# Second factors of a feature-cross layer: fetched by SBUF transfers from features turned in float32, instead of selected by matmuls

## The chip, the cores and the metric

The kernel runs on one core of one Trainium2 chip. The metric is the device time of one execution in microseconds (us), on that core. Engines are named PE (TensorE matmuls), PEld (its weight loads), DVE (VectorE), ACT (ScalarE), POOL (GpSimd), SP (SyncE); SPq is SyncE's queue of issued transfers.

## The reference: what is computed

512 samples have 39 ids each; every id looks up a row of 16 floats in its table. Then come two layers of a compressed interaction network and a small tower:

```python
e = stack([tbl_f[ids[:, f]] for f in range(39)], axis=1)          # 512 x 39 x 16
for W in [W0, W1]:                                                 # 39*39 x 128, 39*128 x 128
    z = einsum('bmd,bnd->bdmn', X0, Xi)
    Xi = einsum('bdp,po->bod', z.reshape(B, D, M0 * mi), W)
    res.append(Xi)
h = concatenate([sum(concatenate(res, axis=1), axis=-1), dense_ctx], axis=1)   # 512 x 272
h = maximum(h @ W_top1 + b_top1, 0); h = maximum(h @ W_top2 + b_top2, 0)
y = h @ W_top3                                                     # 512 x 1
```

## The kernel before, in words

**Tiles, chunks, steps.** The 512 samples are four tiles of 128. A tile is four chunks of 32 samples, and a chunk has 32 x 16 = 512 columns (sample, dimension). Layer 1 uses that X0 and Xi are the same there: only 780 products of unordered feature pairs are needed, with the two weights of a pair added (`w0p` + `w0m`). 780 pairs make 7 steps of up to 128 rows (`PT` = 7) for each chunk: 16 chunks x 7 = 112 pair steps. A step s belongs to chunk i = s // 7.

**One step.** The first factor is `xa`, features in rows p % 39, columns of the chunk. The second factor comes from PE: `select(s)` (line 801) multiplies a 0/1 matrix `sel` with `xs`, the features split into three bfloat16 parts on 117 rows, into one of two PSUM banks `b_bank`. DVE multiplies both (line 629) into `z`. ACT rounds the product (`z_hi`, line 440), DVE takes the remainder (`z_lo`, line 643), and PE adds three matmuls for the step (lines 822 to 824, `layer1`, 5 steps behind). In two steps of each chunk of tiles 0 and 1, listed in `DIRECT`, the product isn't split and one float32 matmul does it (line 816). The seventh step holds only 12 pairs; its three combinations are packed into 96 rows and take one matmul (line 819). `xa` itself is made by a selection too: `fill_a` on PE (line 779), a copy on ACT (line 392).

**Features.** They are gathered to `feat` by indirect transfers of POOL, and for small tables looked up on PE: DVE compares ids with row numbers (`match`, line 544), PE multiplies (`look_up`, line 737), DVE sums the parts (`embed`, line 567). DVE splits the features in three parts (`rest_hi`, `rest_mid`, lines 520 and 527), PE turns them (`turn_x`, line 757, 16 bfloat16 turns a tile), ACT copies them to `xs` (line 383).

**Layer 2** of a chunk: ACT copies the result `xi` (line 456), PE turns it (line 831), ACT and DVE split it (`xit_hi`, `xit_lo`, lines 462 and 650). Meanwhile PE turns 40 rows of `xa` (line 788), ACT and DVE split that into `xt` (lines 400 and 657), and SyncE spreads `xt` over the block diagonal of `diag` with 8 transfers (line 355). PE then has four G blocks a chunk (`g_block`, lines 846 to 848, three matmuls into the single bank `g_bank`), each copied out by ACT (`take_g`, line 448). When a tile's 16 G blocks are there, `layer2` multiplies them with W1 (line 861), spread over later steps. The tower (lines 877, 879, 886, 896) ends the kernel: for three tiles between the last steps, for the fourth at the end.

**What sets the order.** Each engine has a program of its own, in which it walks the step number s and does what is due there. The places are counted in steps: a G block r of chunk i stands at s = 7i + 17, 19, 21 and 23 (`G_AT`), on PE and, behind the rounding of product s, on ACT. SyncE walks chunks. For chunk i it waits until `xt` is split, from chunk 2 on also until the four G blocks of chunk i - 2 are summed (`diag` has two halves), and issues 8 transfers:

```python
for i in range(CHUNKS):
    sp.wait_ge(*after(turn_taken, "xt", i, 0))
    if i >= 2:
        sp.wait_ge(g_summed, SUBS * (i - 1))
    for b in range(SB):
        sp.dma_start(diag[b * D:(b + 1) * D, i % 2, :, :, b, :] ...
```

The three pieces of W1 follow the transfers of chunks 0 to 2, the tower's weights those of chunk 3, the context those of chunk 6.

## Time and profile before

| | |
|---|---|
| median of 3 runs | 267.83 us (267.39 to 270.22) |
| profiled execution | 266.88 us |
| its span in the trace | 264.7 us |
| mean granted clock of TensorE | 0.955 |
| PE busy | 241.8 us, 91% |
| DVE busy | 190.1 us, 72% |
| ACT busy | 138.9 us, 52% |
| POOL busy | 126.9 us, 48% |

The span is the time between the first and the last instruction in the trace, and the execution takes a little more. Busy time of PE is modelled (a matmul's record overlaps the next), so the rate of matmuls is read from start to start. Issuing of transfers is not counted as busy; SyncE's issues stand in the timeline of its queue. "Idle before" names what released an engine that had been waiting.

### The profile page before, as it was taken

The numbers are of one execution on the slowest core, as the hardware profiler recorded it, in microseconds if no ns is written. First come the engines' busy times: TensorE is split into PE (matmuls) and PEld (weight loads), VectorE is DVE, ScalarE is ACT, GpSimd is POOL, SyncE is SP. The second block draws the span as 40 slices with busy tenths as digits, with TensorE's granted clock in tenths as the row PEclk, the third lists the DMA queues.
The fourth block names the chain that finished last, engine by engine and source line by source line (L and its number), as shares of the span: only waits on it lengthen the run. The fifth ranks groups of instructions, "written<-read, shape, count | busy, mean of one in ns | idle before, by whom it ended". The sixth has DMA issues, their size and how long they took to land.

```text
span 264.7 us, 4983 instructions
## 1 busy us (share of the span) xinstructions
PE 241.8 (91%) x1776; PEld 186.6 (70%) x1776; DVE 190.1 (72%) x324; ACT 138.9 (52%) x267; POOL 126.9 (48%) x188
## 2 busy tenths in 40 slices
PE   4656947598999999999999999999999999999996
PEld 4656845354577667678767778787777878876695
DVE  1389997989976999975779999659979876410001
ACT  4607222236547677465648667476757654353102
POOL 4778888878787788878787870000000000000000
PEclk9959775799999999999999999999999999999999
DMA  3661000153502644111211211010100101010000
GB/s 73 179 163 22 7 5 9 17 123 58 137 5 26 147 107 110 18 18 10 46 31 19 28 10 25 0 27 4 24 14 12 22 5 22 3 29 0 0 2 0
DMA packets 30962, 10.33 MB, mean 39 GB/s; under 512 B 21034, under 2 KB 30218, under 8 KB 30938
## 3 DMA queue, kind: packets, MB, share of 16 engines
q1 hardware_dynamic: 27674, 9.17, 15.4%
q0 software_dynamic: 3264, 0.84, 4.2%
q8 instruction: 14, 0.23, 0.4%
q14 instruction: 10, 0.08, 0.1%
HBM read 7.38 MB, written 0.00 MB: 28 GB/s over the span
## 4 chain that ended last, share of the span: by engine, by line
PE 77%; DVE 16%; DMA 3%; issue 2%; ACT 1%; SPq 0%; DVEq 0%; ACTq 0%
PE s_bank L861 14%; PE b_bank L801 9%; PE l_bank L822 7%; PE l_bank L824 7%; PE l_bank L823 7%; DVE w_sb L544 4%; PE l_bank L816 4%; PE g_bank L846 4%; PE g_bank L847 4%; PE g_bank L848 4%; DMA numbers<-row_numbers 3%; PE b_bank L886 3%; PE xi_bank L831 2%; DVE g L555 2%; PE turn_bank L788 2%; PE xi_bank L757 2%
## 5 line engine op out<-in xcount | busy, mean ns | idle before, releaser
L329 POOL DMA_INDIRECT feat<-tbl,ids_sb x102 | 112.2, 1100 | 30.5 <-POOL pad L327 22.2
L629 DVE TENSOR_TENSOR z<-xa,b_bank 128x512 f32<-128x512 f32 (+1 forms) x112 | 75.8, 681 | 27.4 <-PE b_bank L801 24.9
L440 ACT ACTIVATE z_hi<-z 128x512 fp32r<-128x512 f32 (+1 forms) x96 | 60.5, 630 | 25.5 <-DVE z L629 22.2
L643 DVE TENSOR_TENSOR z_lo<-z,z_hi 128x512 fp32r<-128x512 f32 x80 | 54.7, 685 | 0.0
L801 PE MATMUL b_bank<-xs,sel 117*128 117x512 bf16 (+1 forms) x112 | 44.7, 401 | 4.2 <-DVE z L629 4.0
L861 PE MATMUL s_bank<-g,w_sb 128*128 128x128 f32 x312 | 46.0, 277 | 0.0
L861 PEld LDWEIGHTS s_bank<-g,w_sb 128*128 128x128 f32 x312 | 41.9, 191 | 1.9 <-issue 1.2
L448 ACT ACTIVATE g<-g_bank 128x320 f32<-128x320 f32 x64 | 27.8, 435 | 27.3 <-PE g_bank L848 27.0
L822 PE MATMUL l_bank<-z_hi,w_hi 128*128 128x512 f32 x80 | 37.6, 470 | 0.0
L801 PEld LDWEIGHTS b_bank<-xs,sel 117*128 117x128 bf16 (+1 forms) x112 | 11.5, 102 | 30.6 <-issue 17.8
L824 PE MATMUL l_bank<-z_hi,w_lo 128*128 128x512 f32 x80 | 31.6, 395 | 0.0
L823 PE MATMUL l_bank<-z_lo,w_hi 128*128 128x512 f32 x80 | 31.4, 393 | 0.0
L846 PE MATMUL g_bank<-diag,xit_hi 128*128 128x320 f32 x64 | 30.9, 484 | 0.0
L847 PE MATMUL g_bank<-diag,xit_hi 128*128 128x320 f32 x64 | 19.9, 311 | 0.0
L848 PE MATMUL g_bank<-diag,xit_lo 128*128 128x320 f32 x64 | 19.7, 307 | 0.0
L824 PEld LDWEIGHTS l_bank<-z_hi,w_lo 128*128 128x128 f32 x80 | 15.0, 188 | 3.4
L650 DVE TENSOR_TENSOR xit_lo<-xi_bank,xit_hi 128x512 fp32r<-128x512 f32 x16 | 10.9, 683 | 7.9 <-ACT xit_hi L462 7.9
L816 PE MATMUL l_bank<-z,w0p 128*128 128x512 f32 x32 | 16.4, 592 | 0.0
L822 PEld LDWEIGHTS l_bank<-z_hi,w_hi 128*128 128x128 f32 x80 | 15.4, 192 | 0.9 <-issue 0.6
L823 PEld LDWEIGHTS l_bank<-z_lo,w_hi 128*128 128x128 f32 x80 | 15.4, 193 | 0.2
L846 PEld LDWEIGHTS g_bank<-diag,xit_hi 128*128 128x128 f32 x64 | 12.6, 196 | 3.7 <-issue 1.3
L327 POOL MEMSET pad<- 128x64 f32 x82 | 14.5, 177 | 0.1
(134 smaller groups left out, 337.8 us busy)
## 6 DMA issues: line engine op xcount, KB each, us to landing
diag<-xt SPq DMA_DIRECT2D x128, 20.0 KB
w_sb<-w SPq DMA_DIRECT2D x3, 832.0 KB, 5.5
feat<-tbl,ids_sb POOLq DMA_INDIRECT x102, 2.6
wt_sb<-wt SPq DMA_DIRECT2D x2, 512.0 KB
g<-small SPq DMA_DIRECT2D x1, 859.4 KB
g<-small SPq DMA_DIRECT2D x1, 500.0 KB
w0p<-w_pair SPq DMA_DIRECT2D x1, 448.0 KB, 12.8
w0m<-w_mirror SPq DMA_DIRECT2D x1, 448.0 KB, 15.4
```

What stands on the lines that cost most here:

```text
L329: nc.gpsimd.indirect_dma_start(feat[:, bt % 2, 0, n * D:(n + 1) * D], None, tables[order[n]], bass.IndirectOffsetOnAxis(ids_sb[:, bt, orde ...
L440: nc.scalar.activation(z_hi[0:rows, s % RING, :], z[0:rows, at, :], ACT.Copy).then_inc(rounded, 1)
L629: nc.vector.tensor_tensor(target, xa[0:rows, bt % 2, c * CB:(c + 1) * CB, :].rearrange("p b d -> p (b d)"), b_bank[s % B_RING][0:rows, :], ...
L643: nc.vector.tensor_sub(low[first:rows, s % RING, :], z[first:rows, SPLITS[s] % Z_RING, :], z_hi[first:rows, s % RING, :].bitcast(f32)).the ...
L801: nc.tensor.matmul(b_bank[s % B_RING][0:ROWS[t], :], sel[:, t, 0:ROWS[t]], columns(bt, c), start=True, stop=True).then_inc(selected, 1)
L822: nc.tensor.matmul(bank[:], w0_hi[:, t, :], z_hi[:, slot, :], start=t == 0, stop=False)
L823: nc.tensor.matmul(bank[:], w0_hi[:, t, :], z_lo[:, slot, :], start=False, stop=False)
L824: nc.tensor.matmul(bank[:], w0_lo[:, t, :], z_hi[:, slot, :], start=False, stop=False).then_inc(l1_used, 1)
L846: nc.tensor.matmul(o, y_hi, x_hi, start=True, stop=False)
L847: nc.tensor.matmul(o, y_hi, x_lo, start=False, stop=False)
L848: nc.tensor.matmul(o, y_lo, x_hi, start=False, stop=True).then_inc(g_summed, 1)
L861: last = nc.tensor.matmul(s2_bank[:, 0:P], w1_sb[:, order[m], :], g[:, bt % 2, m, :], start=m == 0, stop=m == F - 1)
```

## The change

- The selections, the fills, `sel`, `xs` and the split into three parts are gone. PE turns the features in float32 (`turn_x`, four times four turns a tile, in banks that held the selections; `turn_c`, 16 short ones, for chunk 0). ACT first copies the 39 features twice beside themselves (`widen`), so that a turn gives 117 rows: row r is feature r % 39. `xa` comes straight from the turns.
- Pairs are ordered by shift: step t holds up to three blocks of 39 rows, block j pairs feature n with n + k, k = 3t + j, k = 0 to 19. So a block's second factor is 39 successive rows of `xa`, from row k on. SyncE fetches it with one SBUF to SBUF transfer to `xb`, a ring of 8 steps: three transfers for a step, two for the seventh. `spread` is called 5 steps ahead.
- SyncE now walks steps. `spread(s + 5)` comes first, the diag transfers of chunk i at s = 7i + 3, with the waits they had; `diag` is laid out so that each has one run of 320 elements a row. W1 follows chunks 2 to 4, the tower's weights chunk 5, the context stays at chunk 6.
- The seventh step has 78 rows and three matmuls like the others. Two direct steps a chunk in tiles 0 and 1 stay where they are. Two more tables are looked up on PE for tiles 2 and 3 (10 instead of 8; a fourth group of matches and look-ups), spread over the first 14 steps. `pad`, which POOL clears between gathers, is 1 column wide instead of 64.

```diff
+BLOCKS = P // F
+SHIFTS = F // 2 + 1
+PT = -(-SHIFTS // BLOCKS)
+ROWS = [F * min(BLOCKS, SHIFTS - BLOCKS * t) for t in range(PT)]
+XP = BLOCKS * F
...
-B_RING = 2
+B_RING = 8
+B_LEAD = 5
 DIRECT = [[1, 4], [2, 5], [], []]
...
-LOOKS = [19, 19, 8, 8]
+LOOKS = [19, 19, 10, 10]
...
-REST_COLS = 64
+REST_COLS = 1
+W1_FROM = 2
...
+DIAG_AT = REST_XT + 1
...
+            def spread(s):
+
+                i, t = divmod(s, PT)
+                bt, c = divmod(i, CPT)
+                slot = s % B_RING
+                if s >= B_RING:
+                    sp.wait_ge(product, s - B_RING + 1)
+                if t == 0:
+                    features_there(sp, i)
+                for j in range(ROWS[t] // F):
+                    k = BLOCKS * t + j
+                    sp.dma_start(xb[j * F:(j + 1) * F, slot, :],
+                                 xa[k:k + F, bt % 2, c * CB:(c + 1) * CB, :].rearrange("p b d -> p (b d)")
+                                 ).then_inc(b_in[slot], 16)
+
+            for s in range(B_LEAD):
+                spread(s)
+            for s in range(LAST):
+                if s + B_LEAD < STEPS:
+                    spread(s + B_LEAD)
+                i = chunk_at(s, DIAG_AT)
+                if i is None:
+                    continue
...
                 sp.wait_ge(*after(turn_taken, "xt", i, 0))
                 if i >= 2:
                     sp.wait_ge(g_summed, SUBS * (i - 1))
                 for b in range(SB):
-                    sp.dma_start(diag[b * D:(b + 1) * D, i % 2, :, :, b, :].bitcast(f32),
-                                 xt[b * D:(b + 1) * D, i % 2, :, :, :].bitcast(f32)).then_inc(diag_in[i % 2], 16)
+                    sp.dma_start(diag[b * D:(b + 1) * D, i % 2, b, :, :, :].rearrange("p h s m -> p (h s m)").bitcast(f32),
+                                 xt[b * D:(b + 1) * D, i % 2, :, :, :].rearrange("p h s m -> p (h s m)").bitcast(f32)
+                                 ).then_inc(diag_in[i % 2], 16)
...
+            def widen(bt, k):
...
+                own, copies = (feat[:, bt % 2, n * F * D:(n + 1 if n == 0 else BLOCKS) * F * D] for n in range(2))
+                nc.scalar.activation(copies.rearrange("p (j c) -> p j c", c=F * D)[:, :, lo * D:hi * D],
+                                     own[:, lo * D:hi * D].unsqueeze(1).broadcast_to([P, BLOCKS - 1, (hi - lo) * D]),
+                                     ACT.Copy).then_inc(widened, 1)
...
-                dve.wait_ge(selected, s + 1)
+                    features_there(dve, i)
+                dve.wait_ge(b_in[s % B_RING], B_IN[s])
                 nc.vector.tensor_tensor(target,
                                         xa[0:rows, bt % 2, c * CB:(c + 1) * CB, :].rearrange("p b d -> p (b d)"),
-                                        b_bank[s % B_RING][0:rows, :], ALU.mult).then_inc(product, 1)
+                                        xb[0:rows, s % B_RING, :], ALU.mult).then_inc(product, 1)
...
+            def turn_x(bt, q):
+
+                turn_free("x", bt, q)
+                if bt and q == 0:
+                    pe.wait_ge(widened, len(groups[0]) + bt)
+                for d in range(XD):
+                    last = nc.tensor.transpose(turn_banks[2 + q % 2][0:XP, d * P:(d + 1) * P], turned(bt, q * XD + d), id32[:])
+                last.then_inc(turn_filled[2 + q % 2], 1)
...
-                elif t == PT - 1:
-                    nc.tensor.matmul(bank[:], w0_rest[:], z_hi[0:REST_ROWS, slot, :],
-                                     start=False, stop=True).then_inc(l1_used, 1)
                 else:
...
+                    nc.tensor.matmul(bank[:], w0_hi[0:rows, t, :], z_hi[0:rows, slot, :], start=t == 0, stop=False)
+                    nc.tensor.matmul(bank[:], w0_hi[0:rows, t, :], z_lo[0:rows, slot, :], start=False, stop=False)
+                    nc.tensor.matmul(bank[:], w0_lo[0:rows, t, :], z_hi[0:rows, slot, :],
+                                     start=False, stop=t == PT - 1).then_inc(l1_used, 1)
```

SyncE's program before, around the diag transfers of chunks 1 to 3 (`w_sb` is W1 on the chip):

```order
L355 DMA diag<-xt 16x8x40 [waits turn_taken0]
L355 DMA diag<-xt 16x8x40 x7
L366 DMA w_sb<-w 128x13x128
L355 DMA diag<-xt 16x8x40 [waits g_summed,turn_taken0]
L355 DMA diag<-xt 16x8x40 x7
L366 DMA w_sb<-w 128x13x128
L355 DMA diag<-xt 16x8x40 [waits g_summed,turn_taken0]
L355 DMA diag<-xt 16x8x40 x7
```

SyncE's program now, around the diag transfers of chunk 3 (the row before them is step 29, the first behind them step 30; `xb` is the ring of second factors):

```order
L355 DMA xb<-xa 39x512 [waits product]
L355 DMA xb<-xa 39x512
L355 DMA xb<-xa 39x512 [waits turn_taken3,turn_taken2,product]
L355 DMA xb<-xa 39x512 x2
L355 DMA xb<-xa 39x512 [waits product]
L355 DMA xb<-xa 39x512 x2
L374 DMA diag<-xt 16x320 [waits g_summed,turn_taken0]
L374 DMA diag<-xt 16x320 x7
L386 DMA w_sb<-w 128x13x128
L355 DMA xb<-xa 39x512 [waits product]
L355 DMA xb<-xa 39x512 x2
```

Before, only W1 and the next diag group stood behind the wait on `g_summed`; now the second factors of the steps to come do.

PE's program before, at step 23: the fourth G block of chunk 0 (`g_bank`), with the selection ahead of it (`b_bank`):

```order
L822 MATMUL l_bank<-z_hi,w_hi 128x512 [waits remainder]
L823 MATMUL l_bank<-z_lo,w_hi 128x512
L824 MATMUL l_bank<-z_hi,w_lo 128x512
L801 MATMUL b_bank<-xs,sel 128x512 [waits product]
L846 MATMUL g_bank<-diag,xit_hi 128x320 [waits g_copied]
L847 MATMUL g_bank<-diag,xit_hi 128x320
L848 MATMUL g_bank<-diag,xit_lo 128x320
L816 MATMUL l_bank<-z,w0p 128x512 [waits product]
```

The same place now:

```order
L806 MATMUL l_bank<-z_hi,w_hi 128x512 [waits remainder]
L807 MATMUL l_bank<-z_lo,w_hi 128x512
L808 MATMUL l_bank<-z_hi,w_lo 128x512
L830 MATMUL g_bank<-diag,xit_hi 128x320 [waits g_copied]
L831 MATMUL g_bank<-diag,xit_hi 128x320
L832 MATMUL g_bank<-diag,xit_lo 128x320
L803 MATMUL l_bank<-z,w0p 128x512 [waits product]
```

The selection is gone, and with it PE's wait on a product there; the G block still waits until ACT has copied the third one (`g_copied`).

## Rows read from the trace of the kernel before

**Rows 1.** The page, busy us (share of the span) x instructions of each engine.

```profile
PE 241.8 (91%) x1776; PEld 186.6 (70%) x1776; DVE 190.1 (72%) x324; ACT 138.9 (52%) x267; POOL 126.9 (48%) x188
```

**Rows 2.** Windows: stretch, length, busy per engine, granted clock, DMA share, GB/s.

```profile
120.00:160.00 40.00, 40.00 (x231) 30.52 (x231) 33.54 (x60) 25.67 (x52) 31.18 (x48) 1.00 0.18 25
160.00:220.00 60.00, 60.00 (x364) 47.70 (x364) 48.79 (x84) 38.81 (x76) 0.00 (x0) 1.00 0.09 14
15.00:17.00 2.00, 1.00 (x25) 1.00 (x26) 1.08 (x2) 0.00 (x0) 1.57 (x2) 0.50 0.94 229
34.00:37.00 3.00, 0.40 (x2) 0.43 (x3) 2.86 (x9) 0.14 (x1) 2.46 (x4) 0.99 0.08 6
37.00:40.00 3.00, 3.00 (x15) 2.82 (x15) 3.00 (x5) 0.39 (x1) 2.46 (x5) 0.50 0.07 6
```

**Rows 3.** Timeline of all engines around a fourth G block: start, us, instruction.

```profile
193.59 0.40 PE L823 MATMUL l_bank<-z_lo,w_hi 128*128 128x512 f32 x1
193.82 0.40 PE L824 MATMUL l_bank<-z_hi,w_lo 128*128 128x512 f32 x1
...
194.10 0.50 PE L846 MATMUL g_bank<-diag,xit_hi 128*128 128x320 f32 x1
...
194.93 0.44 ACT L448 ACTIVATE g<-g_bank 128x320 f32<-128x320 f32 x1 [0.93 <-PE g_bank L848]
194.97 0.58 SPq L355 DMA_DIRECT2D diag<-xt  x1
```

**Rows 4.** Waits: engine, line and releaser, us in total, times, longest.

```profile
SPq L353 <- PE g_bank L848: 88.6, 14, 15.2
```

**Rows 5.** Timeline of SyncE's queue: the first issues, and three later stretches.

```profile
2.09 0.30 SPq L340 DMA_DIRECT2D numbers<-row_numbers  x1
2.43 0.34 SPq L342 DMA_DIRECT2D g<-small  x1
2.81 0.36 SPq L343 DMA_DIRECT2D id<-ident  x1
3.21 2.27 SPq L344 DMA_DIRECT2D sel<-select  x1
...
87.30 0.59 SPq L366 DMA_DIRECT2D w_sb<-w  x1
...
130.25 0.41 SPq L361 DMA_DIRECT2D feat<-wt  x1
130.71 0.42 SPq L360 DMA_DIRECT2D feat<-dense_t  x1
...
135.28 5.11 SPq L355 DMA_DIRECT2D diag<-xt  x8
...
183.50 12.70 SPq L355 DMA_DIRECT2D diag<-xt  x10
```

**Rows 6.** Groups by line and shape: count, busy us, mean ns, idle before.

```profile
L629 DVE TENSOR_TENSOR z<-xa,b_bank 128x512 f32<-128x512 f32 x96 | 65.2, 682 | 27.3 <-PE b_bank L801 24.9 <-ACT xa L392 2.1
L440 ACT ACTIVATE z_hi<-z 128x512 fp32r<-128x512 f32 x80 | 50.4, 631 | 23.8 <-DVE z L629 20.8 <-PE l_bank L816 1.2 <-PE l_bank L824 0.6
L448 ACT ACTIVATE g<-g_bank 128x320 f32<-128x320 f32 x64 | 27.8, 435 | 27.3 <-PE g_bank L848 27.0
L757 PE MATMUL xi_bank<-id,feat 128*117 128x128 bf16 x32 | 7.0, 371 | 0.0
```

**Rows 7.** DMA issues: size each, median us from issue to landing.

```profile
w_sb<-w SPq DMA_DIRECT2D x3, 832.0 KB, 5.5
...
feat<-dense_t SPq DMA_DIRECT2D x3, 32.0 KB, 1.8
```

**Rows 8.** Timeline of DVE: the first product, and around the last one.

```profile
42.63 0.69 DVE L629 TENSOR_TENSOR z<-xa,b_bank 128x512 f32<-128x512 f32 x1 [1.40 <-ACT xa L392]
...
223.75 0.68 DVE L643 TENSOR_TENSOR z_lo<-z,z_hi 128x512 fp32r<-128x512 f32 x1
224.35 0.68 DVE L629 TENSOR_TENSOR z<-xa,b_bank 96x512 f32<-96x512 f32 x1
```

More of the change, by code:

```diff
@@ L90 @@
 CTX_ROWS = 96
-XJ = 2
+XQ = 4
+XD = D // XQ
 def direct(s):
@@ L100 @@
 DIRECT_STEPS = [s for s in range(STEPS) if direct(s)]
+B_IN = [sum(16 * ROWS[q % PT] // F for q in range(s % B_RING, s + 1, B_RING)) for s in range(STEPS)]
 def chunk_at(s, offset):
@@ L310, in after, with features_there @@
             return sems[k], n + 1
+        def features_there(engine, i):
+            bt, c = divmod(i, CPT)
+            if i == 0:
+                for k in range(2):
+                    engine.wait_ge(*after(turn_taken, "c", 0, k))
+            elif c == 0 or i == 1:
+                for q in (XQ - 2, XQ - 1):
+                    engine.wait_ge(*after(turn_taken, "x", bt, q))
         GATE = [0, 3 * P, B]
         MLP_MM = H1T + H2T + 1
-        mlp_bank = [*b_bank, l1_bank[0], s2_bank, *b_bank]
+        mlp_bank = [*x_bank, l1_bank[0], s2_bank, *x_bank]
         @block.gpsimd
@@ L426, in _ @@
             nc.scalar.activation(w0_hi[:], w0p[:], ACT.Copy).then_inc(w0_rounded, 1)
-            take_x(0, 0, signal=chunk0_taken)
-            take_a(0)
-            take_x(0, 0, first=CB)
+            for k in range(len(groups[0])):
+                widen(0, k)
+            take_c(0)
             def round_z(s):
@@ L762, in features_there @@
-            def features_there(i):
-                bt, c = divmod(i, CPT)
-                if i == 0:
-                    pe.wait_ge(chunk0_taken, XJ)
-                elif c == 0 or i == 1:
-                    for k in range(XJ):
-                        pe.wait_ge(*after(turn_taken, "x", bt, k))
-            def columns(bt, c):
-                return xs[:, bt % 2, c * CB:(c + 1) * CB, :].rearrange("p b d -> p (b d)")
-            def fill_a(i):
-                turn_free("a", i, 0)
-                features_there(i)
-                k = fill["a", i, 0][0]
-                nc.tensor.matmul(turn_banks[k][:], sel[:, PT, :], columns(i // CPT, i % CPT),
-                                 start=True, stop=True).then_inc(turn_filled[k], 1)
+                    pe.wait_ge(widened, len(groups[0]))
@@ new lines, in turn_c @@
+                half = D // 2
+                for d in range(half):
+                    last = nc.tensor.transpose(turn_banks[2 + k][0:XP, d * CB:(d + 1) * CB],
+                                               turned(0, k * half + d)[0:CB], id32[0:CB, 0:CB])
+                last.then_inc(turn_filled[2 + k], 1)
+            def turn_x(bt, q):
[5 more added lines that the diff above has]
+                last.then_inc(turn_filled[2 + q % 2], 1)
@@ L791, in turn_a @@
                 last.then_inc(turn_filled[fill["xt", i, 0][0]], 1)
-            def select(s):
-                i, t = divmod(s, PT)
-                bt, c = divmod(i, CPT)
-                if s >= B_RING:
-                    pe.wait_ge(product, s - B_RING + 1)
-                if t == 0:
-                    features_there(i)
-                nc.tensor.matmul(b_bank[s % B_RING][0:ROWS[t], :], sel[:, t, 0:ROWS[t]], columns(bt, c),
-                                 start=True, stop=True).then_inc(selected, 1)
             def layer1(s):
                 i, t = divmod(s, PT)
-                bank, slot = l1_bank[i % 2], s % RING
+                bank, slot, rows = l1_bank[i % 2], s % RING, ROWS[t]
                 if s == 0:
-                    pe.wait_ge(w0_split, 3)
+                    pe.wait_ge(w0_split, 1)
+                    pe.wait_ge(embedded, 4)
                 if direct(s):
@@ L905, in _ @@
             pe.wait_ge(table_rest, 2)
-            look_up(0, 0, look_blocks[0])
+            for c in range(look_blocks[0]):
+                look_up(0, c)
             for job in range(ids_done[1], len(ids_jobs)):
```

397 lines of the change are left out of this document (153 added, 244 removed).

## The prediction

> **What bounds the kernel now.** I first read busy time and TensorE's clock [rows 1], then the same by stretches [rows 2]. From 120 us to 220 us PE is busy without a gap at the 2.4 GHz level (granted clock 1.00), while VectorE (DVE) is busy 48.79 of 60 us between 160 and 220. So PE's throughput sets the pace there. In that stage a chunk, which is 7 pair steps, takes about 11.4 us (112 steps in 16 chunks; the fourth G block of two successive chunks, read through the diag transfers behind them, are at 183.50 and 194.97 us in [rows 3, 5]). Earlier, down to about 45 us, DVE and PE share the bound.
>
> Next I read what SyncE's queue (SPq) does. It has almost nothing to do and waits 88.6 us in all for G blocks [rows 4]. That wait is harmless now, because nothing but the diag transfers stands behind it. What one issue costs is in [rows 5]: simple two-dimensional transfers, behind one another, start at 130.25 and 130.71 us, 0.46 apart; the 128x128 identity has 0.40 to the next start, the small row numbers 0.34; eight diag transfers of three dimensions take 5.11, or 0.64 each. These rows decide the case.
>
> **What goes.** PE loses 112 selections and 16 fills, each a 512-column matmul. The rate is the start-to-start time of two 512-column matmuls in [rows 3], 193.59 to 193.82: 0.225 us with rounding. 128 x 0.225 = 28.8 us, all of it on the path from 60 us on. ScalarE loses 16 copies of xa. DVE loses 24 subtractions that split features; those for tile 0 stand ahead of the first product and go with four of five matches there.
>
> **What comes on the engines.** Each last step of a chunk has three 512-column matmuls instead of one: 16 x 2 x 0.225 = 7.2 us of PE. Turning in float32 keeps 64 turns, plus 16 short ones for chunk 0; before, 32 bfloat16 turns into one bank show 7.0 us busy [rows 6]. In float32 they could cost nothing more or twice that (0 to 14 us for all 64). Ten more matches and 40 short look-up matmuls lie in tile 0 (0 to 9 us of PE at the rate of a long one; I take 4, being short). ScalarE copies 1248 features wide per tile: by 0.631 for 512 columns [rows 6], 1.5 us each; it is busy 52% and hides them. If PE still set the pace the sum were -28.8 + 7.2 + 4 = about -18 us. I take the float32 turns at nothing, since PE will be idle as the next part shows.
>
> **What comes on SyncE.** 320 transfers of 39 rows by 2 KB, 20 a chunk, and still 8 diag transfers a chunk, now two-dimensional. Nearest rows: 0.40 and 0.46 a start; ends 0.34 (the row numbers) and 0.64 (a diag transfer of before). I take 0.45 for all. 28 x 0.45 = 12.6 us of queue time a chunk, already more than the 11.4 that a chunk takes now.
>
> It is worse, since order counts. The order shows that in chunk i SyncE first issues second factors up to step 7i+8, then waits for the fourth G block of chunk i-2, issues 8 diag transfers, and only then step 7i+9. PE does that G block at its step 7i+9, and only after ScalarE copied the third one out, which ScalarE does after rounding product 7i+7. So a loop closes once a chunk, from product 7i+7 to product 7i+14:
> - From the start of product 7i+7 to the end of the G block: multiply 0.68, rounding 0.63, copy of G 0.44 [rows 6], a G block 0.83 (194.10 to the copy's start 194.93, [rows 3]), 0.1 for hand-overs: 2.7 us.
> - Then 8 diag and 17 second-factor issues (3+3+3+3+2+3) until the last of step 7i+14 has begun: 24 x 0.45 = 10.8, and from that issue to landing 1.8 [rows 7].
> Sum 15.3 us a chunk. Where DVE has no direct steps (tiles 2 and 3) it is a little later: product 7i+9 can start at 2.7 + 10 x 0.45 + 1.8 = 9.0, then come five products, five remainders and the xit one at 0.60 start to start [rows 8], and 0.3: 6.9, in all 15.9. Even with issues for nothing the loop would be 2.7 + 1.8 + 6.9 = 11.4, as long as a chunk now; so what PE saves can't be had.
>
> The Trainium skill, page "DMA: Bandwidth & Descriptors", section "Issuing engines are not separate DMA queues", says that the time to initiate a transfer is usually small beside the transfer. By that rule the loop would keep only the transfers: 80 KB x 20 a chunk, and the change could win. The trace speaks against it here: a simple issue costs 0.46 us on its queue, while 80 KB at the 229 GB/s of 15 to 17 us [rows 2] are 0.35 us. The same page ("Why a DMA increments its semaphore by 16 and not by 1") says that the number of engines must divide the rows, 13 for 39; no row here shows it for this shape.
>
> The transfers themselves: 1.6 MB a chunk, 7.0 us at that 229 GB/s, against 15: hidden, but for what is queued ahead of them.
>
> **The sum.**
> - Start: the first product is at 42.6 [rows 8] now. Without split and matches the features turn earlier, but a transfer comes in between; I take the first issue at 40.5 (bounds 38 and 43). Up to product 21 SyncE issues 63 + 16 = 79 transfers: 40.5 + 78 x 0.45 + 1.8 + 1 for a wait on xt = 78.4.
> - Products 21 to 105: five loops of 15.3 and seven of 15.9 = 187.8.
> - In chunks 2, 3 and 4 a W1 piece is issued ahead of step 7i+9; it takes 5.5 us to land [rows 7] and step 7i+9 lands behind it, 2.5 late each: 7.5 (bounds 2 and 10). Chunk 5: 1 MB of tower weights, 4 (0 to 6). Chunk 6: six transfers, 6 x 0.45 = 2.7. Together 14; bounds 5 and 19.
> - From product 105 to the last, 111: 2.7 + 21 x 0.45 + 1.8 = 14.0.
> - Tail: now 264.7 - 224.35 = 40.4 [rows 8]. PE will have less backlog of steps there; 38 (36 to 41).
> Sum 78.4 + 187.8 + 14 + 14 + 38 = 332.2 of span. The profiled execution takes 2.2 us beside its span (266.88 against 264.7), and it lies 0.9 under the median shown: 332.2 + 2.2 = 334.4; on the median's footing 335. I forecast 333.
>
> TensorE's clock can add to it. PE was busy 0.40 of the 3 us from 34, and behind it the granted clock was 0.50, the 1.2 GHz level, against 0.99 before [rows 2]. Each loop leaves PE idle some 3 to 5 us. A G block at half clock costs 0.8 more, 12 loops 10 us: in the upper end, not in the sum.
>
> Bounds: issue at 0.34 gives loops of 2.7 + 24 x 0.34 + 1.8 = 12.7, which DVE stretches to 13.7 and 14.8; with a start to product 21 of 72 the sum is 309, and with the small terms at their low ends 298. Issue at 0.60 gives loops of 18.9 and 388. That is the price of three-dimensional transfers, which these are not, so I stop at 370.
>
> **Rivals.**
> 1. SyncE's rate alone bounds; the G wait costs nothing since PE runs ahead of DVE once the selections are gone. For it: PE's wait for product is off. Against: ScalarE's copy of G stands behind a rounding in its program. Then 440 issues x 0.45 = 198, 7 for weights: 40.5 + 198 + 7 + 1.8 + 38 + 2.2 = 288.
> 2. The other side, faster: PE relief comes through. SyncE would have to begin the next issue while one is running, so that 28 issues take under 6 us a chunk and the G block came before product 7i+6; the queue would decide from about 0.2 us an issue. Against: every row of [rows 5] has the next start after the end. Time 267.8 - 18 = about 250; with the loop at 11.4 us as above it is 265, no change.
> 3. The issues cost more than the simple rows: 0.60, as a W1 piece (0.59) and the diag transfers have it, or they queue up so that SyncE is held, as it was for 2.27 us by the selections' transfer of 117 rows [rows 5]. 388. Against: these are two-dimensional and short.
>
> **Chances.** Forecast loop 0.75; rival 1 0.10; rival 3 0.08; rival 2 0.07, of it 0.04 faster and 0.03 unchanged. A measurement here tells about 1% from no change. Slower by over 1%: 0.93. The range 298 to 370 leaves out rival 1 and 2 and the upper part of 3, under 2 in 10 in all.
>
> **What would show it.** Right: SPq busy most of the span and issues 0.45 apart; DVE's idle time before products released by xb transfers, one long idle (5 to 6 us) a chunk before product 7i+9; the diag issues directly behind a fourth G block; products 7i+7 some 15.5 us apart; PE busy under 75%. Wrong: second-factor issues under 0.3 us apart; no idle of DVE behind the diag group; a product spacing under 12 us.

## The result, and the profile after

The changed kernel takes 464.8 us (median of 10 runs, 463.8 to 467.2), against 267.9 us for the kernel before on the same chip (267.0 to 270.2). The ratio is 1.736 (95% interval 1.730 to 1.741). The forecast was 333 us with a range of 298 to 370: the direction and the mechanism came out, the size did not. The profiled execution has a span of 465.0 us, so all times below can be set against 332.2, the span that the prediction had summed up. Executions over 1.5% above the fastest of their kernel, which occur in one experiment below, are left out of its median and its ratio.

The page of the profile after, busy time and granted clock, which answers to [rows 1]:

```profile
PE 270.5 (58%) x1744; PEld 216.7 (47%) x1744; DVE 188.3 (40%) x308; ACT 136.5 (29%) x266; POOL 115.8 (25%) x180
PEclk9895675659596757659595859687867695878999
```

No engine is busy for more than 58% of the span, and DVE and ACT do the same busy time as before (188.3 against 190.1, 136.5 against 138.9). So no instruction of DVE or ACT became slow. PE's busy time rose from 241.8 although 112 selections are gone. The digits of the clock go with that: from about 35 us on the granted clock goes up and down between slices, where before it was 0.99 and 1.00 in the stretches from 53 us on. The same stretch as in [rows 2], of the kernel after (columns: stretch, length, busy time of PE, PEld, DVE, ACT, POOL, granted clock, DMA share, GB/s):

```profile
160.00:220.00 60.00, 29.42 (x124) 22.44 (x122) 18.02 (x29) 14.75 (x29) 0.00 (x0) 0.72 0.34 95
```

In 60 us DVE is busy 18.02 us where it was 48.79. That is the slowdown in one row. Who waits for whom stands in the page's groups, which answer to [rows 6]:

```profile
L644 DVE TENSOR_TENSOR z<-xa,xb 117x512 f32<-117x512 f32 (+1 forms) x112 | 77.3, 691 | 226.5 <-DMA xb<-xa 224.5
L326 POOL DMA_INDIRECT feat<-tbl,ids_sb x98 | 105.5, 1076 | 29.5 <-POOL pad L324 21.1
```

The product itself is as quick as before (mean 691 ns from SBUF, 681 ns with the second factor in PSUM). DVE was idle 226.5 us ahead of it, and 224.5 of that ended with the landing of a second factor. ACT waited 251.4 us for products, which is the same wait one engine on. The chain that ended last, by engine:

```profile
PE 32%; SPq 28%; DMA 16%; issue 9%; DVE 7%; POOL 5%; ACT 2%; DVEq 0%; ACTq 0%
```

SyncE's queue, which had little to do before, is 28% of the chain. What one issue costs is read from the line that issues second factors, L355, over the whole run (durations in ns, minimum, median, maximum):

```profile
L355 SPq DMA_DIRECT2D xb<-xa x320: 743/743/1675, 40.2 to 423.1; - x160
```

And the queue's timeline at two places, around the start and around chunk 12 (start, duration, what was issued; this answers to [rows 5]):

```profile
40.17 20.68 SPq L355 DMA_DIRECT2D xb<-xa  x26
60.96 5.02 SPq L374 DMA_DIRECT2D diag<-xt  x8
66.03 15.79 SPq L355 DMA_DIRECT2D xb<-xa  x20
81.86 4.99 SPq L374 DMA_DIRECT2D diag<-xt  x8
...
360.02 4.97 SPq L374 DMA_DIRECT2D diag<-xt  x8
365.04 5.57 SPq L355 DMA_DIRECT2D xb<-xa  x7
```

20 second factors take 15.79 us, 0.79 each from start to start with no wait between them. Eight diag transfers take 4.97 to 5.02, 0.62 each, against 5.11 before: two dimensions instead of three bought almost nothing. The prediction had put 0.45 on both. What SyncE's queue waited for, answering to [rows 4]:

```profile
SPq L372 <- PE g_bank L832: 49.1, 14, 7.3
```

The wait for G blocks is shorter than before (49.1 against 88.6 us), but now second factors stand behind it. One turn of the loop, in chunk 12, from DVE's, ACT's and PE's timelines:

```profile
357.21 0.69 DVE L644 TENSOR_TENSOR z<-xa,xb 117x512 f32<-117x512 f32 x1 [1.00 <-DMA xb<-xa]
358.47 0.42 ACT L482 ACTIVATE g<-g_bank 128x320 f32<-128x320 f32 x1
359.64 0.31 PE L832 MATMUL g_bank<-diag,xit_lo 128*128 128x320 f32 x1
369.26 0.69 DVE L644 TENSOR_TENSOR z<-xa,xb 117x512 f32<-117x512 f32 x1 [8.37 <-DMA xb<-xa]
```

Product 7i+7 starts at 357.21, ACT copies the third G block at 358.47, the fourth is done at 359.95 (359.64 + 0.31), and the first diag transfer is issued at 360.02: 2.8 us from the product. Then come the eight diag transfers, and step 7i+9 is first issued at 365.04. Its product starts at 369.26, with DVE idle 8.37 us. This is the loop of the prediction, place for place, at higher prices.

The four products that the sum was built on, answering to [rows 8]. They are the first one, product 21, product 105 and the last, 111. Product 21 also needed the landing of its second factors, though the row names another releaser; the sum of issues below ends at the same time:

```profile
44.52 0.69 DVE L644 TENSOR_TENSOR z<-xa,xb 117x512 f32<-117x512 f32 x1 [4.45 <-DMA xb<-xa]
...
102.45 0.69 DVE L644 TENSOR_TENSOR z<-xa,xb 117x512 f32<-117x512 f32 x1 [1.49 <-ACT z_hi L474]
...
403.15 0.69 DVE L644 TENSOR_TENSOR z<-xa,xb 117x512 f32<-117x512 f32 x1 [1.00 <-DMA xb<-xa]
...
425.58 0.69 DVE L644 TENSOR_TENSOR z<-xa,xb 78x512 f32<-78x512 f32 x1 [0.30 <-DMA xb<-xa]
```

### The profile page after: what moved, and what is told of

It is laid out like the page before. It is cut to its first block, busy times and chain, and to the rows that moved or that the text cites. A ratio compares the mean times of both kernels' runs of the same rounds, so it can differ in the third digit from the quotient of the medians.

```text
span 465.0 us, 5198 instructions
## 1 busy us (share of the span) xinstructions
PE 270.5 (58%) x1744; PEld 216.7 (47%) x1744; DVE 188.3 (40%) x308; ACT 136.5 (29%) x266; POOL 115.8 (25%) x180
## 4 chain that ended last, share of the span: by engine, by line
PE 32%; SPq 28%; DMA 16%; issue 9%; DVE 7%; POOL 5%; ACT 2%; DVEq 0%; ACTq 0%
DMA xb<-xa 15%; SPq L374 14%; SPq L355 12%; PE s_bank L845 6%; POOL feat L326 5%; DVE z L644 4%; PE l_bank L806 3%; PE l_bank L807 3%; PE l_bank L808 3%; PE g_bank L830 3%; PE x_bank L775 3%; PE g_bank L832 2%; PE g_bank L831 2%; PE l_bank L803 2%; PE x_bank L870 2%
## 5 line engine op out<-in xcount | busy, mean ns | idle before, releaser
L644 DVE TENSOR_TENSOR z<-xa,xb 117x512 f32<-117x512 f32 (+1 forms) x112 | 77.3, 691 | 226.5 <-DMA xb<-xa 224.5
L474 ACT ACTIVATE z_hi<-z 117x512 fp32r<-117x512 f32 (+1 forms) x96 | 60.6, 631 | 251.6 <-DVE z L644 251.4
L326 POOL DMA_INDIRECT feat<-tbl,ids_sb x98 | 105.5, 1076 | 29.5 <-POOL pad L324 21.1
L655 DVE TENSOR_TENSOR z_lo<-z,z_hi 117x512 fp32r<-117x512 f32 (+1 forms) x96 | 65.5, 683 | 0.0
L806 PE MATMUL l_bank<-z_hi,w_hi 117*128 117x512 f32 (+1 forms) x96 | 53.5, 558 | 0.0
L807 PE MATMUL l_bank<-z_lo,w_hi 117*128 117x512 f32 (+1 forms) x96 | 44.7, 466 | 0.0
L808 PE MATMUL l_bank<-z_hi,w_lo 117*128 117x512 f32 (+1 forms) x96 | 44.2, 461 | 0.0
L808 PEld LDWEIGHTS l_bank<-z_hi,w_lo 117*128 117x128 f32 (+1 forms) x96 | 22.3, 233 | 5.8
L806 PEld LDWEIGHTS l_bank<-z_hi,w_hi 117*128 117x128 f32 (+1 forms) x96 | 22.7, 236 | 0.9 <-issue 0.2
L807 PEld LDWEIGHTS l_bank<-z_lo,w_hi 117*128 117x128 f32 (+1 forms) x96 | 22.8, 237 | 0.6 <-issue 0.2
L775 PE MATMUL x_bank<-id,feat 128*117 128x128 f32 x64 | 16.3, 401 | 10.6 <-ACT feat L444 6.6
L803 PE MATMUL l_bank<-z,w0p 117*128 117x512 f32 x32 | 21.3, 757 | 0.0
L831 PEld LDWEIGHTS g_bank<-diag,xit_hi 128*128 128x128 f32 x64 | 15.3, 239 | 2.2 <-issue 0.2
```

What stands on the lines that cost most here:

```text
L326: nc.gpsimd.indirect_dma_start(feat[:, bt % 2, n * D:(n + 1) * D], None, tables[order[n]], bass.IndirectOffsetOnAxis(ids_sb[:, bt, order[n ...
L474: nc.scalar.activation(z_hi[0:rows, s % RING, :], z[0:rows, at, :], ACT.Copy).then_inc(rounded, 1)
L644: nc.vector.tensor_tensor(target, xa[0:rows, bt % 2, c * CB:(c + 1) * CB, :].rearrange("p b d -> p (b d)"), xb[0:rows, s % B_RING, :], ALU ...
L655: nc.vector.tensor_sub(z_lo[0:rows, s % RING, :], z[0:rows, SPLITS[s] % Z_RING, :], z_hi[0:rows, s % RING, :].bitcast(f32)).then_inc(remai ...
L806: nc.tensor.matmul(bank[:], w0_hi[0:rows, t, :], z_hi[0:rows, slot, :], start=t == 0, stop=False)
L807: nc.tensor.matmul(bank[:], w0_hi[0:rows, t, :], z_lo[0:rows, slot, :], start=False, stop=False)
```

## The experiments

The theory after the result: SyncE's queue sets the pace, by the price of its issues (0.79 and 0.62 us) and, on top, by the loop through the G block. The rivals: that the order costs most and the price little; that the transfers, not their issues, are slow; and, for what the change would bring with the queue out of the way, that PE's relief of 18 us is there to be had.

### What one issue costs: 25 transfers in the idle end of the kernel before

SyncE issues groups of transfers to tiles that are no longer in use, and waits for them before the output. `src` is `xa` in SBUF, `mem` is W1 in HBM; the numbers are rows and columns.

```diff
+            for lo in (0, 39, 78):
+                shot(0, lo, 39, 512, src)
+            for lo in (0, 16, 32):
+                shot(1, lo, 16, 512, src)
+            for lo in (0, 39, 78):
+                shot(2, lo, 39, 512, mem)
...
```

> The kernel before, with 25 transfers issued by SyncE at its idle end (after the last layer-1 matmul) into buffers no longer used; nothing of the result changes. In the changed kernel a second-factor transfer takes 0.74 us on the queue and 0.79 to the next start, against 0.42 and 0.46 for the 16x512 transfers from HBM that I priced it by. Theory A, the source: an issue from SBUF to SBUF costs more than one from HBM; then 16x512 and 39x512 from HBM take 0.42 and the same two from SBUF 0.6 to 0.75. Theory B, the number of rows: it goes with 39 rows (an odd number, or more rows for a smaller number of engines), from either source; then 39x512 takes 0.74 from both, 16, 32 and 128 rows 0.42 to 0.6. Theory C, bytes: 39x64 takes less than 39x512, and 128x512 most of all.

266.3 us (one run, so only the issues are read from it, not the time). One issue of each kind on SyncE's queue: from SBUF 39 and 16 rows of 2 KB, from HBM 39 and 16 rows, from SBUF 13 and 32 rows, 39 rows of 256 bytes, 117 and 128 rows of 2 KB:

```profile
237.78 0.74 SPq L384 DMA_DIRECT2D z<-xa  x1
239.18 0.58 SPq L384 DMA_DIRECT2D z<-xa  x1
241.05 0.36 SPq L384 DMA_DIRECT2D z<-w  x1
242.26 0.42 SPq L384 DMA_DIRECT2D z<-w  x1
244.88 0.74 SPq L384 DMA_DIRECT2D feat<-xa  x1
246.26 0.59 SPq L384 DMA_DIRECT2D feat<-xa  x1
249.19 0.74 SPq L384 DMA_DIRECT2D feat<-xa  x1
250.78 0.77 SPq L384 DMA_DIRECT2D xs<-xa  x1
252.20 0.60 SPq L384 DMA_DIRECT2D w0m<-xa  x1
```

From HBM an issue is 0.36 to 0.42 us, from SBUF 0.58 to 0.77. Among those from SBUF, 16, 32 and 128 rows cost 0.58 to 0.60; 13, 39 and 117 rows cost 0.74 to 0.77. Bytes don't matter: 39 rows of 256 bytes cost as much as 39 rows of 2 KB, and 128 rows less than 39. So the price was not a matter of size, and for the diag transfers hardly one of dimensions (0.64 against 0.62). It goes with where the source lies, plus a second part for these row counts. From HBM only two-dimensional transfers were tried; a three-dimensional W1 piece has 0.59 in [rows 5], so there the shape may count. The prediction had priced it from rows whose source was HBM.

The Trainium skill ("DMA: Bandwidth & Descriptors", section "Why a DMA increments its semaphore by 16 and not by 1") gives for 39, 13 and 117 rows 13 engines and for 16, 32 and 128 rows 16. The dear group here is the one with 13, but the page ties no issue time to it, and from HBM 39 rows were the cheaper ones (0.36 against 0.42). Why an SBUF source costs more was not found.

### The changed kernel with the diag transfers six steps later

They move behind the issues of steps up to 7i+14, so that no second factor waits for the fourth G block. The W1 pieces, the tower's weights and the context, which follow the diag transfers, move with them. Nothing else changes.

```diff
-DIAG_AT = REST_XT + 1
+DIAG_AT = REST_XT + 7
```

> The changed kernel with its diag transfers six steps later in SyncE's program (s = 7i + 9 instead of 7i + 3), so that second factors up to step 7i + 14 are issued ahead of the wait on the G blocks. Loop theory: the wait leaves the path from product 7i+7 to 7i+14 and only the rate of issues is left, 20 x 0.79 + 8 x 0.62 = 20.8 us a chunk against 22.9 to 24 measured; 14 chunks, so 25 to 45 us less, about 430. Rival, rate alone already binds: no change (465). Rival, transfers or their landing bind: no change either.

420.1 us (418.9 to 421.7), ratio 1.569 (1.556 to 1.582). SyncE's queue around two chunks:

```profile
292.75 4.98 SPq L374 DMA_DIRECT2D diag<-xt  x8
297.78 15.79 SPq L355 DMA_DIRECT2D xb<-xa  x20
313.67 4.97 SPq L374 DMA_DIRECT2D diag<-xt  x8
```

There is next to no gap left (SyncE waits 2.1 us for G blocks in all, against 49.1): one chunk is 20 x 0.79 + 8 x 0.62 = 20.8 us, and it measures 20.92. The longest wait of DVE fell from 15.8 to 9.4 us. So the order of the queue is worth 45 us of the slowdown, and the issue rate alone leaves 420.

### The changed kernel with second factors fetched 7 steps ahead

```diff
-B_LEAD = 5
+B_LEAD = 7
```

> The changed kernel with second factors issued 7 steps ahead instead of 5 (the ring has 8 slots); diag transfers where the change has them. Loop theory: SyncE now waits for the fourth G block with step 7i+10 issued, so only steps 7i+11 to 7i+14 (11 transfers) are left behind it before product 7i+14: 2.8 + 8 x 0.62 + 10 x 0.79 + 2.65 = 18.3, under the rate of 20.8. So the rate decides, 21.2 us a chunk, and the time is that of the late diag transfers, 420 to 430. Rival, lead does nothing since issues alone set the pace: then the late diag transfers gained by something else, and this stays at 465.

431.6 us (429.7 to 435.1), ratio 1.611 (1.603 to 1.619). From one diag group to the next:

```profile
336.29 6.05 SPq L374 DMA_DIRECT2D diag<-xt  x8
342.39 15.79 SPq L355 DMA_DIRECT2D xb<-xa  x20
358.28 1.81 SPq L374 DMA_DIRECT2D diag<-xt  x3
```

Here the loop is opened by a longer lead instead of a later place. It is 21.99 us from one diag group to the next in these rows, of which the first group's eight issues take 1.1 more than the 4.97 of others; the group before it lies 20.91 away (315.38 to 336.29). SyncE's wait for G blocks falls from 49.1 to 15.2 us, in four chunks only, so a little of the loop is left, and the time is just above the 420 to 430 expected. Two edits that have only the loop in common take 33 and 45 us away; that settles the loop.

### Transfers of 32 rows instead of 39

Seven rows of each block of second factors are left out (they stay zero), so the rows count 32 and the price of an issue falls by its second part. The diag transfers stand where the change put them.

```diff
-                    sp.dma_start(xb[j * F:(j + 1) * F, slot, :],
-                                 xa[k:k + F, bt % 2, c * CB:(c + 1) * CB, :]...
+                    sp.dma_start(xb[j * F:j * F + 32, slot, :],
+                                 xa[k:k + 32, bt % 2, c * CB:(c + 1) * CB, :]...
```

> The changed kernel with transfers of 32 rows instead of 39 (seven rows of each block keep zeros, which a memset writes at the start: part of the second factors is left out, so the output is not the reference's). Diag transfers where the change has them. Issue theory with the table of the probe (0.62 to the next start at 32 rows from SBUF, 0.79 at 39): 16 x 0.17 = 2.7 us less in the loop and 20 x 0.17 = 3.4 in the rate, 14 chunks: 38 to 54 us less than 465, 411 to 427. Rival, bytes: 18% fewer bytes, the issue cost the same: no change.

439.5 us (439.3 to 440.3), ratio 1.642 (1.633 to 1.650). 20 issues in a row:

```profile
229.89 12.63 SPq L356 DMA_DIRECT2D xb<-xa  x20
```

0.63 each from start to start, as the single ones above promised, and the whole falls by 25 us. So the price of an issue moves the time, but by less than the expectation had it. The loop's own count gives 23.05 - 16 x 0.16 = 20.5 us a chunk. The shortest distance between two diag groups is 20.8 us (337.16 to 357.92), the most are 21.3 to 24.9. What takes the place of the issues is seen in chunk 8, from the timelines of DVE, ACT, PE and SyncE's queue:

```profile
242.10 0.69 DVE L647 TENSOR_TENSOR z<-xa,xb 117x512 f32<-117x512 f32 x1 [0.53 <-DMA xb<-xa]
```

```profile
244.84 0.42 ACT L484 ACTIVATE g<-g_bank 128x320 f32<-128x320 f32 x1
...
245.54 0.71 PE L848 MATMUL s_bank<-g,w_sb 128*128 128x128 f32 x4
...
246.79 0.31 PE L833 MATMUL g_bank<-diag,xit_hi 128*128 128x320 f32 x1
```

```profile
247.48 3.04 SPq L376 DMA_DIRECT2D diag<-xt  x5
```

From product 7i+7 to the first diag issue it is 5.4 us, against 2.8 in chunk 12 of the changed kernel. The copy of the third G block starts 2.74 us after the product instead of 1.26, since ACT rounds that product only at 244.31, behind the split of layer 2's input and, in this chunk, of the context. From that copy to the diag issue it is 2.64 us instead of 1.55: PE has turns, layer-2 and layer-1 work of its own ahead of the fourth G block. SyncE's wait for G blocks is 71.0 us in all, against 49.1. When the queue's part of the loop shrinks, the other engines' part grows.

### A third of the second factors issued by ScalarE

On top of the later diag transfers, ScalarE issues the third block of each step, behind its work for the step three before.

```diff
-                for j in range(ROWS[t] // F):
+                for j in range(2):
...
+                act.dma_start(xb[2 * F:3 * F, slot, :], ...).then_inc(b_in[slot], 16)
...
+                if s + 3 < STEPS:
+                    spread_third(s + 3)
```

> The changed kernel with late diag transfers (s = 7i + 9), and the third block of each step (6 of 20 transfers a chunk) issued by ScalarE, three steps ahead, the other 14 by SyncE. Rate theory: SyncE needs 14 x 0.79 + 8 x 0.62 = 16.0 us a chunk instead of 20.8, ScalarE gets 4.7 us of issues a chunk; 16 chunks x 4.8 = 75 us less than the 420 of late diag transfers, about 345. Rival, the transfers themselves or their landing bind (the same bytes on the same engines): no change, 415 to 420.

355.6 us (354.7 to 355.8), ratio 1.327 (1.320 to 1.334): 64 us less than with the later diag transfers alone, for the same transfers, landings and bytes. SyncE's queue over one chunk:

```profile
226.70 5.18 SPq L374 DMA_DIRECT2D diag<-xt  x8
231.92 12.64 SPq L355 DMA_DIRECT2D xb<-xa  x14
244.66 5.47 SPq L374 DMA_DIRECT2D diag<-xt  x8
```

DVE's wait for second factors falls to 107.0 us in all. If the transfers had been the limit, this run could not have been faster; it is the issues. ScalarE's take 0.79 us each (median; 96 of them). A chunk by SyncE's issues alone is 14 x 0.79 + 8 x 0.62 = 16.0 us, and here it is 17.96. In that chunk 1.5 us are a wait of SyncE's queue for a copy of `xa`. In all it waits 12.0 us for products to free a slot of the ring and 4.2 us for a G block, and eight diag issues take 5.2 to 6.3 us beside ScalarE's issues, against 4.97. Together these are more than the 10.6 us that are missing to the expected 345; which of them count, no run shows.

### No second factors at all

What is the change worth with the queue out of the way? This kernel issues no second factor and multiplies `xa` by itself: the second factor is left out. All other work stays.

```diff
-                for j in range(ROWS[t] // F):
+                for j in range(0):
...
-                dve.wait_ge(b_in[s % B_RING], B_IN[s])
...
-                                        xb[0:rows, s % B_RING, :], ALU.mult).then_inc(product, 1)
+                                        xa[0:rows, bt % 2, c * CB:(c + 1) * CB, :]..., ALU.mult).then_inc(product, 1)
```

> The changed kernel without its 320 second-factor transfers: the product multiplies xa with itself, so the second factor is left out and the output is not the reference's; all else stays, the diag transfers too. It prices what the change takes off PE and DVE when SyncE costs nothing. My sum of the first part said 18 us less than before (about 250). Loop theory: nothing of the loop is left, 245 to 258. If the other parts of the change (float32 turns, the widening, seventh steps of three matmuls, the later first product) cost what the 465 us show, it stays far over 268.

290.2 us (287.9 to 291.5), ratio 1.083 (1.073 to 1.093), slower than before with the queue empty. That was not expected. Three rows show where it went, two waits and the gathers' group, then the gathers' timeline and one row of DVE's:

```profile
PE x_bank L774 <- ACT feat L444: 29.3, 3, 16.1
...
ACT feat L444 <- DMA feat<-tbl,ids_sb: 15.1, 1, 15.1
```

```profile
L326 POOL DMA_INDIRECT feat<-tbl,ids_sb x98 | 146.1, 1490 | 29.4 <-POOL pad L324 21.1 <-issue 5.8 <-DMA ids_sb<-ids 2.5
```

```profile
93.08 5.22 POOL L326 DMA_INDIRECT feat<-tbl,ids_sb  x1 [0.27 <-POOL pad L324]
...
98.69 0.94 POOL L326 DMA_INDIRECT feat<-tbl,ids_sb  x1 [0.27 <-POOL pad L324]
...
100.02 6.46 POOL L326 DMA_INDIRECT feat<-tbl,ids_sb  x1 [0.27 <-POOL pad L324]
```

```profile
97.46 0.69 DVE L661 TENSOR_TENSOR xit_lo<-xi_bank,xit_hi 128x512 fp32r<-128x512 f32 x1
```

A gather takes 1490 ns in the mean here, against 1100 before and 1076 in the changed kernel, whose DVE is mostly idle. The median is only 1030; single ones take 5 to 7.8 us. PE then waits for features. The gather from 93.08 to 98.30 spans eight DVE instructions with both operands in SBUF, products and remainders back to back from 92.59 on, and it ends just behind the first one that reads PSUM, `xit_lo` above. So does the longest: 7.79 us from 162.19, with `xit_lo` at 169.08 (an `xt` that read PSUM at 162.83 didn't end it). Nor is every gather held: the one at 98.69 takes 0.94 us beside a remainder and a product. The new theory: an unbroken stream of DVE instructions with both operands in SBUF holds POOL's gathers up. Remainders alone don't, it seems: they read SBUF twice in the kernel before too, but there products that read PSUM stand between them, and the median gather takes 953 ns.

### The same without the gathers of tiles 2 and 3

```diff
-                    for n in range(max(lo, LOOKS[bt]), hi):
+                    for n in range(max(lo, LOOKS[bt]), hi if bt < 2 else 0):
```

> The changed kernel without its 320 second-factor transfers (the product multiplies xa with itself) and without the gathers of tiles 2 and 3 (they keep the rows of tiles 0 and 1 where nothing is looked up), so both are left out of the result. Gather theory: in the run without transfers the slowed gathers set the end (287 us of span); without them PE and DVE set it: 250 to 262, which is what the relief of PE would be worth. Rival, gathers were only incidental and the float32 turns, widening and longer seventh steps cost the time: 280 to 290 as before.

258.7 us (10 runs, 257.5 to 266.1, of which four are left out of the median), ratio 0.969 (0.965 to 0.973). So the gathers were what bound the kernel above: 31 us went with them. What is left, 8 to 9 us under the kernel before, is about what PE's relief is worth here, less than the 18 us that the prediction put on it; this kernel leaves work out, so its time is no version's.

### The kernel before with both factors in SBUF

The selections are still made on PE and waited for, but the product reads `xa` twice, so that the only change is where the second factor lies, and the right one is left out.

```diff
-                                        b_bank[s % B_RING][0:rows, :], ALU.mult).then_inc(product, 1)
+                                        xa[0:rows, bt % 2, c * CB:(c + 1) * CB, :]..., ALU.mult).then_inc(product, 1)
```

> The kernel before, whose product multiplies xa with itself from SBUF instead of with the selection in PSUM; the selections are still made and waited for, so the second factor is left out of the result and nothing else changes. Gather theory: with both factors in SBUF, DVE holds POOL up; a gather's mean rises from 1.10 us to about 1.49 as in the run without transfers, 102 gathers end 30 to 40 us later than 158 us, and the last tile waits for them: 275 to 295. Rival, the slower gathers of the run without transfers come from something else of the change (one-column pad, widening, turns): gathers stay at 1.10 and the time at 267.

273.7 us (273.4 to 274.2), ratio 1.023 (1.017 to 1.028). The gathers' group:

```profile
L329 POOL DMA_INDIRECT feat<-tbl,ids_sb x102 | 120.7, 1184 | 30.5 <-POOL pad L327 22.2 <-issue 5.8 <-DMA ids_sb<-ids 2.5
```

DVE then waits for tile 2's gathers, a wait of 5.04 us that the kernel before doesn't have:

```profile
119.40 0.29 DVE L520 TENSOR_TENSOR feat<-feat 128x128 f32<-128x128 f32 x1 [5.04 <-DMA feat<-tbl,ids_sb]
```

With one operand moved from PSUM to SBUF and nothing else, a gather goes from 1100 to 1184 ns and the kernel is 6 us slower. The effect is real, but it is about a fifth of what the kernel without second factors showed, and the time lies under the 275 to 295 expected. What makes up the rest is open. It isn't only that DVE ran ahead there: its product 42 starts at 104.98 us, against 104.81 here and 104.74 in the kernel before, and by then it already has eight gathers of over 1.6 us from 54 us on, against two here.

The Trainium skill ("SBUF — State Buffer", section "SBUF: two separate sides") says that VectorE and GpSimd share a port pair that one instruction holds whole, also a VectorE instruction with two SBUF inputs, against a GpSimd one that reads SBUF. The runs agree that the two engines meet. By the rule a gather would be held to the end of one such instruction, 0.69 us; the 5.22 us above span eight of them. That one gather loses to several in a row would fit, but no run shows it.

### Part of the change alone, on the kernel before

If an issue is dear, a few transfers a chunk may still pay, where SyncE is idle. One step of each chunk (shifts 17 to 19) gets its second factor by three transfers, issued a chunk ahead; the other 663 pairs stay with the selections.

```diff
+TX = 3
+SHIFTED = (17, 18, 19)
...
+            spread(0)
...
+                if i + 1 < CHUNKS:
+                    spread(i + 1)
...
+                if t == TX:
+                    return
```

> The kernel before, with one of the seven steps of a chunk (the fourth, pairs of shifts 17 to 19, 117 rows) taken from three SyncE transfers, one chunk ahead; the other six stay selections, the seventh holds 23 pairs in 128 rows. PE loses 16 selections, 16 x 0.225 = 3.6 us where it sets the pace; SyncE issues 3 x 0.79 + 8 x 0.64 = 7.5 us a chunk, under the 11.4 of a chunk, and waits for G blocks with a chunk of lead. Issue theory: 264 us, 1.3% faster. Rival, transfers from SBUF disturb DVE's or PE's reads, or come late: no change or slower.

271.4 us (270.9 to 273.7), ratio 1.015 (1.008 to 1.022). DVE's waits for second factors, and SyncE's queue around the longest:

```profile
DVE z L652 <- DMA xb<-xa: 5.6, 3, 2.7
```

```profile
87.35 0.60 SPq L386 DMA_DIRECT2D w_sb<-w  x1
88.05 2.48 SPq L361 DMA_DIRECT2D xb<-xa  x3
```

The added `return` leaves the selection out. The transfers are issued right behind a piece of W1, 832 KB, and their product starts only at 93.92, 3.4 us after the last was issued. Two versions were to take that away. The first issues W1 and the tower's weights behind the next chunk's second factors:

> The kernel before with one transferred step of seven, as before, and the W1 pieces and tower weights issued behind the next chunk's second factors instead of ahead of them. In the first version DVE waited 5.6 us for three second factors that stood behind a W1 piece. Queue theory: these 5.6 us go, and 264 to 266 us come out. Rival: the loss is elsewhere (gathers slowed by products with both factors in SBUF, or selections that wait for products): 269 to 271.

268.2 us (12 runs, 266.7 to 270.2), ratio 1.002 (0.998 to 1.005). Of the 5.6 us that DVE waited for second factors 4.0 are still there, and neither version so far is as fast as expected. The second also fetches only in chunks 8 to 15, where PE alone sets the pace:

> The kernel before with the fourth step's second factor transferred in the last 8 chunks only (tiles 2 and 3, where PE has no idle time and the gathers are nearly over), selected in the first 8; weights issued as before them. PE theory: 8 x 0.225 = 1.8 us less than before, 265.5. Rival, PE's saving is eaten by waits of selections and DVE: no difference.

268.1 us (12 runs, 266.7 to 270.6), ratio 1.005 (1.002 to 1.009), not the 265.5 expected. In the stretch of [rows 2]:

```profile
160.00:220.00 60.00, 59.61 (x363) 47.29 (x362) 49.18 (x86) 39.42 (x78) 0.00 (x0) 1.00 0.16 34
```

PE does the same number of matmuls in the 60 us, 363 for 364, but it is no longer without a gap. The last product:

```profile
223.99 0.68 DVE L667 TENSOR_TENSOR z<-xa,b_bank 128x512 f32<-128x512 f32 x1
```

It comes 0.36 us earlier than in [rows 8]. Eight selections at 0.225 us are 1.8 us, and of these no more than 0.36 arrive there. Where the rest goes isn't shown. No kernel that computes the whole result beats the one before.

## Why the prediction was right in kind and wrong in size

**The bound before and the loop: right.** SyncE's wait for the G block was harmless and became harmful when second factors were queued behind it. The loop stands in the trace at its places (2.8 us from product 7i+7 to the first diag issue, 2.7 predicted; DVE's one long idle before product 7i+9), and opening it by a later place or a longer lead gives 45 or 33 us back. Rival 1, no cost of the order, falls with that. Rival 2, a time of 250 to 265 us, wanted issues that overlap; they don't, and even with no second factor issued the kernel is at 290.

**The step that failed: "I take 0.45 for all."** The mechanism was right and the size of one term of the sum was not: the issue price, which enters 448 times (320 second factors and 128 diag transfers). A second-factor issue is 0.79 us and a diag issue 0.62. A smaller term was off too: from the start of the last issue to the product 2.65 us pass instead of 1.8, which had been read from a transfer from HBM as well. With these the loop is

2.8 + 8 x 0.62 + 16 x 0.79 + 2.65 = 23.05 us,

and the diag groups at 337.06, 360.02 and 383.00 us lie 22.97 apart. The prediction's was 15.3; of the 7.7 us between them 6.8 are the issue price and 0.85 the landing. The slip has a place in its argument: of the nearest rows it took those of the same form (two-dimensional), whose sources were in HBM, and set aside the diag transfers at 0.64, the ones with the same source, because they had three dimensions. In two dimensions they cost 0.62. Rival 3 had 0.60 and 388 us, and was put off for the same reason; the price of a second factor was above even its figure, and so the time above its 388 and above the upper bound of 370.

**Where the 132.8 us between 332.2 and 465.0 lie:**

| part | predicted | measured | difference |
|---|---|---|---|
| to product 21 | 78.4 | 102.45 | +24.0 |
| 12 chunks, products 21 to 105, at the loop's length | 187.8 | 276.0 (12 x 23.0) | +88.2 |
| what single chunks add | 14 | 24.7 (300.7 - 276.0) | +10.7 |
| products 105 to 111 | 14.0 | 22.4 | +8.4 |
| tail | 38 | 39.4 | +1.4 |

The first row is the issue price again: 40.2 + 63 x 0.79 + 16 x 0.62 + 2.65 = 102.5. The first issue itself was foreseen at 40.5 and came at 40.17.

**What single chunks add: half right.** Most diag groups lie 22.7 to 24.7 us apart. The exceptions are 27.8 (chunk 1 to 2), 30.5 (5 to 6, 182.07 to 212.59), 26.7 (6 to 7) and 28.5 (9 to 10). The tower's weights and the context were in the sum: 4 and 2.7 us there, 2.6 and 2.9 of issues in the trace. The W1 pieces, for which 2.5 us each were taken, make the distance between diag groups 0.8 to 1.7 us longer. Not in the sum was that in chunks 2, 6 and 10 PE and ACT also turn and copy the next tile's features. In chunk 6 product 7i+7 starts at 205.26 and the diag group at 212.59, 7.3 us later instead of 2.8; in chunks 2 and 10 it is 7.2 and 8.0. These three make some 14 of the 24.7 us. "I take the float32 turns at nothing, since PE will be idle" was wrong for the turns that stand ahead of the fourth G block, since idle time elsewhere doesn't hide what lies in the loop.

**The clock.** The prediction kept half-clock stretches for the upper end. The mean granted clock fell to 0.754 (0.955 before), and between 160 and 220 us it is 0.72. How much of the 465 us that is no run shows. In chunk 12 above, the G block ran at the quick rate and the loop still took its 23 us, and the loops agree with the sum of issues without a term for the clock.

**PE's relief: wrong, though hidden here.** The -18 us assumed that DVE's product costs the same from SBUF as from PSUM. It does for DVE itself (691 against 681 ns), but not for POOL beside it. With no second factors to fetch, the kernel is at 290 us; only without the gathers of two of the four tiles does it come to 259.

## What to carry to other kernels

Price an issue from a row with the same source, destination and row count, before its form: on a queue that does nothing else, 0.45 against 0.79 us decided most of 133 us here, and a change that replaces one 0.225 us matmul by three issues on one queue needs that count first. When transfers move onto an in-order queue, list each wait already there and follow it round: if what is behind it feeds what it waits for, the whole loop is added to each turn. And when an engine's operand moves from PSUM to SBUF, look at what the other engines do at the time, not only at the instruction's own duration.

## What the runs showed of the hardware that was not expected

- An issue of 39 or 16 rows of 2 KB took 0.36 and 0.42 us on SyncE's queue from HBM, and 0.74 and 0.58 from SBUF. From SBUF, 13, 39 and 117 rows took 0.74 to 0.77, and 16, 32 and 128 rows 0.58 to 0.60, whatever the bytes (20 KB diag pieces 0.59, 39 x 256 bytes 0.74).
- The Trainium skill ("DMA: Bandwidth & Descriptors", "Issuing engines are not separate DMA queues") says that initiating a transfer is usually short beside the transfer. Here it was the other way: 0.79 us of issue for 80 KB that take 0.35 us at the 229 GB/s of [rows 2], and DMA was busy 34% of the stretch at 160 us.
- ScalarE's issues of the same transfers took 0.79 us (median) beside SyncE's, whose eight diag issues grew from 4.97 to between 5.2 and 6.3 us: the second queue's issues ran mostly in parallel, and the time fell by 64 us.
- POOL's indirect gathers, 0.94 us at their shortest, took up to 7.8 us while DVE ran products and remainders in succession, nearly all with both operands in SBUF.
- PE's granted clock did not stay at half when PE was busy only half of the time; it alternated, and the mean over 160 to 220 us was 0.72 with PE busy 29.42 of 60 us.
